# First stage of an eight-layer network: row scales up front, normalisation on ScalarE, two buffers of convolved rows, another order of convolution and lengths

## The edit

The scales of all rows are computed at the beginning in three chains (row 0, rows 1 and 2, rows 3 to 7), into a table with one scale and one shift for each tile. The normalisation moves from VectorE to ScalarE, as an Identity with that scale and shift. `xc` gets two buffers. TensorE turns row b + 1 after the first tile of row b. ScalarE applies the Silu of row b + 1 ahead of taking the last tile of row b. In VectorE's loop `convolve(b + 1)` now stands ahead of `lengths(b - 1)`. The loops are unrolled.

```diff
-        xc = sb("xc", [P, KC, SEQ])
+        xc = sb("xc", [P, 2, KC, SEQ])
-        x_scale = sb("x_scale", [P, 2, TPB])
+        x_scale = sb("x_scale", [P, 6, NT])
...
         @block.tensor
-            def row(b, last=False, more=True):
+            def row(b):
                 pe.wait_ge(xc_ready, b + 1)
                 for j in range(TPB):
                     wait_from(pe, tile_read, 3 * (TPB * b + j - 1))
...
-                    if j == 1 and not last:
+                    if j == 0 and b + 1 < BATCH:
                         turn_input(b + 1)
...
         @block.scalar
+            def normalise(b):
+                part = [n for n, end in enumerate(PARTS) if b < end][0]     # PARTS = (1, 3, BATCH)
+                act.wait_ge(scales_ready, part + 1)
+                wait_from(act, turned, b)
+                for j in range(TPB):
+                    t = TPB * b + j
+                    last = act.activation(xn[:, j, :], core.X[:, t, :], ACT.Identity, bias=x_scale[:, 5, t:t + 1], scale=x_scale[:, 0, t:t + 1])
+                last.then_inc(xn_ready, 1)
...
-            def row(b, last=False, more=True):
-                wait_from(act, tile_ready, TPB * b)
+            def bend(b):
+                wait_from(act, tile_ready, TPB * (b - 1))
                 for k in range(KC):
                     act.wait_ge(conv_ready, KC * b + k + 1)
-                    done = act.activation(xc[:, k, :], conv[:, k, :], ACT.Silu)
+                    done = act.activation(xc[:, b % 2, k, :], conv[:, k, :], ACT.Silu)
                 done.then_inc(xc_ready, 1)
...
+            normalise(0)
+            act.wait_ge(loaded, 16 * 4)
+            act.wait_ge(consts, 2)
+            copy_input(0)
+            normalise(1)
+            bend(0)
+            for b in range(BATCH):
                 for j in range(TPB):
+                    if j == TPB - 1 and b + 1 < BATCH:
+                        bend(b + 1)
+                    take(b, j)
+                    if j == 0 and b + 1 < BATCH:
+                        copy_input(b + 1)
+                    if j == 1 and b + 2 < BATCH:
+                        normalise(b + 2)
...
         @block.vector
-            def front_rms(b):
...
+            def scales(first, end):
+                own = slice(TPB * first, TPB * end)
+                for t in range(own.start, own.stop):
+                    chain.mark(dve.bn_stats(core.row_stats[:, t, :], core.X[:, t, :]))
+                chain.wait()
+                for t in range(own.start, own.stop):
+                    chain.mark(dve.bn_aggr(core.row_mv[:, t, :], core.row_stats[:, t, :]))
+                chain.wait()
+                y, v, half, scratch, y2, shift = (x_scale[:, i, own] for i in range(6))
+                mean, var = core.row_mv[:, own, 0], core.row_mv[:, own, 1]
+                chain.mark(dve.tensor_scalar(v, var, LN_EPS, None, ALU.add))
+                rsqrt(dve, chain, y, v, half, scratch)
+                chain.link(dve.tensor_tensor(v, y, y, ALU.mult))
+                chain.link(dve.tensor_tensor(v, v, var, ALU.mult))
+                chain.link(dve.tensor_scalar(v, v, 1e-6, None, ALU.add))
+                rsqrt(dve, chain, y2, v, half, scratch)
+                chain.link(dve.tensor_tensor(y, y, y2, ALU.mult))
+                dve.scalar_tensor_tensor(out=shift, in0=mean, scalar=-1.0, in1=y, op0=ALU.mult, op1=ALU.mult).then_inc(scales_ready, 1)
...
-            def row(b, last=False, more=True):
-                if not last:
-                    convolve(b + 1)
-                lengths(b)
-                if more:
-                    dve.wait_ge(turned, b + 2)
-                    front_rms(b + 2)
-                chain.restart()
...
+            scales(0, PARTS[0])
+            dve.wait_ge(core.x_loaded, 16)
+            scales(PARTS[0], PARTS[1])
+            dve.wait_ge(loaded, 16 * 4)
+            convolve(0)
+            scales(PARTS[1], PARTS[2])
             chain.restart()
-            rows_but_two(dve, row)
+            for b in range(BATCH):
+                if b + 1 < BATCH:
+                    convolve(b + 1)
+                if b > 0:
+                    lengths(b - 1)
+                chain.restart()
+            lengths(BATCH - 1)
```

More of the change, by code:

```diff
@@ L242, in delta_project @@
     QK = 2 * DIM
+    PARTS = (1, 3, BATCH)
     with ExitStack() as ctx:
@@ L258, in delta_project @@
         pq = ps("pq", [P, 2, 2, SEQ])
-        loaded, consts = sem("loaded"), sem("consts")
+        loaded, consts, scales_ready = sem("loaded"), sem("consts"), sem("scales_ready")
         xn_ready, turned, xs_ready, conv_ready, xc_ready = (sem(n) for n in ("xn_ready", "turned", "xs_ready", "conv_ready", "xc_ready"))
@@ L285, in row @@
                         for k in range(KC):
-                            done = pe.matmul(pq[:, j % 2, half, 0:hi - lo], xc[:, k, j * P:(j + 1) * P], w[:, k, lo:hi],
+                            done = pe.matmul(pq[:, j % 2, half, 0:hi - lo], xc[:, b % 2, k, j * P:(j + 1) * P], w[:, k, lo:hi],
                                              start=k == 0, stop=k == KC - 1)
                     done.then_inc(tile_ready, 1)
-                    if j == 1 and not last:
+                    if j == 0 and b + 1 < BATCH:
                         turn_input(b + 1)
@@ L293, in _ @@
             pe.wait_ge(loaded, 16 * 4)
-            rows_but_two(pe, row)
+            for b in range(BATCH):
+                row(b)
         @block.scalar
         def _(act):
-            act.wait_ge(loaded, 16 * 4)
-            act.wait_ge(consts, 2)
+            def normalise(b):
[6 more added lines that the diff above has]
+                last.then_inc(xn_ready, 1)
             def copy_input(b):
@@ L306, in copy_input @@
                 last.then_inc(xs_ready, 1)
-            def row(b, last=False, more=True):
-                wait_from(act, tile_ready, TPB * b)
+            def bend(b):
+                wait_from(act, tile_ready, TPB * (b - 1))
                 for k in range(KC):
                     act.wait_ge(conv_ready, KC * b + k + 1)
-                    done = act.activation(xc[:, k, :], conv[:, k, :], ACT.Silu)
+                    done = act.activation(xc[:, b % 2, k, :], conv[:, k, :], ACT.Silu)
                 done.then_inc(xc_ready, 1)
-                for j in range(TPB):
[L315 to L325, removed]
@@ new lines, in take @@
+            def take(b, j):
+                act.wait_ge(tile_ready, TPB * b + j + 1)
+                heads = slice(HEADS * b, HEADS * (b + 1))
+                for c in range(3):
+                    src = pq[:, j % 2, c // 2, c % 2 * DIM:c % 2 * DIM + DIM].rearrange("p (h e) -> p e h", e=HD)
+                    act.activation(qkv[:, j, c * HD:(c + 1) * HD, heads], src, ACT.Copy).then_inc(qk_ready if c == 1 else tile_read, 1)
+                for c in range(2):
+                    at = DIM + c * HEADS
+                    done = act.activation(gates[:, j, c, heads], pq[:, j % 2, 1, at:at + HEADS], ACT.Sigmoid,
+                                          bias=gate_bias[:, c:c + 1])
+                done.then_inc(tile_read, 1)
@@ L326, in row @@
+            normalise(0)
[5 more added lines that the diff above has]
+            for b in range(BATCH):
+                for j in range(TPB):
+                    if j == TPB - 1 and b + 1 < BATCH:
+                        bend(b + 1)
+                    take(b, j)
+                    if j == 0 and b + 1 < BATCH:
                         copy_input(b + 1)
-            copy_input(0)
-            rows_but_two(act, row)
+                    if j == 1 and b + 2 < BATCH:
+                        normalise(b + 2)
@@ L339, in row @@
                 wait_from(pool, qk_done, b)
-                own = qkv[:, :, 0:2 * HD, bass.ds(HEADS * b, HEADS)]
+                own = qkv[:, :, 0:2 * HD, HEADS * b:HEADS * (b + 1)]
                 pool.tensor_tensor(sq[:, :, :, :], own, own, ALU.mult).then_inc(sq_ready, 1)
-            row(0)
-            with pool.Fori(1, BATCH) as b:
+            for b in range(BATCH):
                 row(b)
@@ L389, in lengths @@
                 for c in range(2):
-                    part = qkv[:, :, c * HD:(c + 1) * HD, bass.ds(HEADS * b, HEADS)]
+                    part = qkv[:, :, c * HD:(c + 1) * HD, HEADS * b:HEADS * (b + 1)]
                     scale = norm[:, 0, :].rearrange("p (j c h) -> p j c h", j=TPB, c=2)[:, :, c, :]
@@ L393, in lengths @@
                 last.then_inc(qk_done, 1)
-            def row(b, last=False, more=True):
-                if not last:
-                    convolve(b + 1)
-                lengths(b)
-                if more:
-                    dve.wait_ge(turned, b + 2)
-                    front_rms(b + 2)
-                chain.restart()
             dve.wait_ge(core.first_loaded, 16)
-            front_rms(0)
+            scales(0, PARTS[0])
+            dve.wait_ge(core.x_loaded, 16)
+            scales(PARTS[0], PARTS[1])
             dve.wait_ge(loaded, 16 * 4)
```

(8 more changed lines are left out.)

## What the kernel has to compute

```python
xn = layernorm(x)                                     # outer layer norm
xn = xn * rsqrt(mean(xn * xn) + 1e-6) * norm1_w       # rms norm
xc = silu(causal_depthwise_conv(xn, conv_w) + conv_b) # 4 taps along the tokens
q = l2norm((xc @ wq).reshape(b, t, 16, 16))           # the lengths of 16 heads
k = l2norm((xc @ wk).reshape(b, t, 16, 16))
v = (xc @ wv).reshape(b, t, 16, 16)
beta, alpha = sigmoid(xc @ wb), sigmoid(xc @ wa + 4.0)
# then: the gated delta rule over q, k, v, beta, alpha (the next stage)
```

## The kernel as it stood

| | before |
|---|---|
| median of 3 runs | 6318.42 us (6309.97 to 6319.09) |
| profiled execution: own time, span | 6320.28 us, 6318.4 us |
| busy over the span: PE, DVE, ACT, POOL | 70%, 71%, 46%, 46% |
| mean granted TensorE clock over the span | 0.842 of full speed |
| 66 to 88 us: PE, DVE, ACT, POOL busy, granted clock | 14.24, 15.88, 10.13, 3.60 us, 0.81 |
| 88 to 110 us: the same | 10.29, 12.13, 6.22, 3.60 us, 0.66 |

### One profiled run, no edit

How to read it: one execution, slowest core, us unless ns; L and a number is a source line. 1 busy time by engine, 2 the same in 40 slices (tenths; PEclk the granted TensorE clock), 3 DMA queues, 4 the chain that set the end, 5 groups by cost and what they waited for, 6 DMA issues and landing times. The chain is left out here.

```text
span 6318.4 us, 67988 instructions
## 1 busy us (share of the span) xinstructions
PE 4405.5 (70%) x19653; PEld 2305.4 (36%) x19852; DVE 4502.8 (71%) x10079; ACT 2937.1 (46%) x5784; POOL 2911.4 (46%) x2104
## 2 busy tenths in 40 slices
PE   4400000798867889888889986399388887688887
PEld 2200000455532333333333332266143433344444
DVE  6699999454166999999999997512676665355554
ACT  3222222113426666666666662344144444387783
POOL 1289898102236888788788875112311110200001
PEclk7655555898878999999999999599598988699997
DMA  1200000001532444444444444323322221243431
GB/s 32 80 0 0 1 0 0 16 0 53 153 101 97 142 139 145 139 149 142 150 143 147 148 142 136 104 80 89 95 71 70 73 65 30 42 75 65 74 51 34
DMA packets 287925, 517.22 MB, mean 82 GB/s; under 512 B 36785, under 2 KB 196978, under 8 KB 287314
## 3 DMA queue, kind: packets, MB, share of 16 engines
q1 hardware_dynamic: 262226, 466.80, 25.4%
q0 software_dynamic: 12288, 33.57, 1.7%
q10 hardware_dynamic: 13056, 12.59, 0.6%
HBM read 428.56 MB, written 84.28 MB: 81 GB/s over the span
## 5 line engine op out<-in xcount | busy, mean ns | idle before, releaser
L1873 POOL TENSOR_TENSOR scans_G<-scans_G,scans_Cs 128x1024 f32<-128x1024 f32 x512 | 1223.3, 2393 | 361.4 <-DVE scans_G L1949 358.1
L1949 DVE TENSOR_TENSOR_SCAN scans_G<-scans_dA,scans_B 128x1024 f32<-128x1024 f32 x512 | 1169.3, 2284 | 57.5 <-ACT scans_dA L1723 5.6
L1571 PE MATMUL scans_py<-scans_G,ident 128*128 128x512 f32 x2048 | 987.7, 605 | 7.5 <-POOL scans_G L1873 4.8
L1723 ACT ACTIVATE scans_dA<-scans_delta,scans_A 128x511 f32<-128x511 f32 x1024 | 669.3, 717 | 254.7 <-DVE scans_G L1949 253.2
L1941 DVE TENSOR_TENSOR scans_B<-scans_B,scans_du 128x1024 f32<-128x1024 f32 x512 | 617.7, 1207 | 4.0 <-PE scans_B L1559 2.3
L1571 PEld LDWEIGHTS scans_py<-scans_G,ident 128*128 128x128 f32 x2048 | 391.3, 193 | 369.9 <-issue 284.2
L1559 PE MATMUL scans_B<-scans_parts,scans_pick 128*128 128x512 bf16 x940 | 292.2, 386 | 228.8 <-DVE scans_G L1949 223.1
L3297 DVE CUSTOM_DVE_ANT_0 causal_prob<-causal_far,causal_pscore 128x384 f32<-128x384 f32 (+3 forms) x512 | 243.5, 485 | 279.1 <-PE causal_pscore L3060 270.2
L480 PE MATMUL scan_pk<-ident,qkv 64*128 64x64 f32 x384 | 51.9, 317 | 542.9 <-ACT scan_kqv L508 509.9
L525 ACT ACTIVATE scan_seen<-scan_states 128x1024 f32<-128x1024 f32 x128 | 131.0, 1024 | 617.6 <-DVE scan_states L637 470.9
L2822 ACT ACTIVATE lsh_prob<-lsh_pscore,lsh_top 128x512 f32<-128x512 f32 x256 | 175.7, 686 | 449.5 <-DVE lsh_top L2901 448.6
(11 more groups left out here) (502 smaller groups left out, 10361.7 us busy)
## 6 DMA issues: line engine op xcount, KB each, us to landing
scans_Cs<-c_rows SPq DMA_DIRECT2D x512, 512.0 KB, 3.7
lsh_stack<-lsh_query_parts SPq DMA_DIRECT2D x256, 128.0 KB, 3.1
causal_stack<-qk_parts SPq DMA_DIRECT2D x256, 128.0 KB, 6.7
lsh_others<-lsh_angles SPq DMA_DIRECT2D x64, 256.0 KB, 4.3
sorted_x<-scan_blank SPq DMA_DIRECT2D x2, 6144.0 KB, 28.9
moe_xs<-sorted_x SPq DMA_DIRECT2D x48, 256.0 KB, 3.2
moe_sorted_y<-moe_ys ACTq DMA_DIRECT2D x48, 256.0 KB, 3.7
qk_parts<-causal_parts SPq DMA_DIRECT2D x24, 512.0 KB, 4.5
```

The source lines that it names most:

```text
L1571: done = pe.matmul(py[:, c % 2, :], core.ident[:, :], G[:, s % REUSE, i, :], start=False, stop=q == NQ - 1 and i == Q - 1)
L1723: done = act.activation(dA[:, s % RING, i, 1:], delta[:, p, c, 1:], ACT.Exp, scale=A[:, side(b), c, Q * q + i:Q * q + i + 1])
L1873: pool.tensor_tensor(G[:, s % REUSE, :, :], G[:, s % REUSE, :, :], Cs[:, s % RING, :, :], ALU.mult).then_inc(hc_ready, 1)
L1949: dve.tensor_tensor_scan(flat(G[:, s % REUSE, :, :]), flat(dA[:, s % RING, :, :]), flat(B[:, s % 2, :, :]), 0.0, ALU.mult, ALU.add).then_i ...
```

## Timing with the edit

Change in run time: -1.3%.

| | before | after |
|---|---|---|
| median, 4 runs each, same chip | 6316.88 us (6309.97 to 6319.09) | 6231.44 us (6227.62 to 6237.76) |
| ratio, 95% interval | | 0.9867 [0.9852, 0.9882] |
| span of the profiled execution | 6318.4 us | 6225.8 us |
| first work of the next stage | 267.1 us | 193.3 us |
| first product of row 2, of row 7 | 76.1, 238.6 us | 65.2, 156.7 us |

The program is 85 us faster in the medians. The first stage ends 73.8 us earlier. Nothing behind it was changed. The profiled span is 92.6 us shorter, 18.8 more than the stage gives, and 16.7 of these lie in the last layer at another clock, as the last experiment shows.

What follows compares the result with a forecast made beforehand. A ring of engines, not one engine, bounds the first stage. Rows 2 to 6 save 83 us, the head nothing, the tail gives back 1 or 2: about 82 us less, 6236 us, range 6217 to 6257.

Steps and rivals of the forecast that it cites:

- The three terms of the sum: First stage: rows 2 to 6 save 83 us, the head nothing, the tail gives back 1 or 2; about 82 us less.
- the rows: First stage, rows 2 to 6: five rows save 33.0 - 16.3 us each, 83 us in all.
- the tail: End of the first stage: squares and two lengths in series give back 1 or 2 us.
- the head: Before row 2: scales cost VectorE 10 and 15 us, eating what rows 0 and 1 gain; row 2 starts near 76 us.
- the ring: First stage: a cycle across engines, not one engine, bounds a 33.0 us row; the change takes out 9.1 us.
- The row: First stage: a row falls from 33.0 to about 16.3 us, VectorE keeping 15.2 us of work.
- The limit: First-stage row: VectorE sets the pace at about 16.3 us, TensorE close behind at 12 to 16 us.
- The way to no gain: First-stage row: early Silu makes product, squares, lengths, convolution run serially, 35 us a row, about 6330 us; slower given 0.02.

Runs made afterwards that it cites:

- the last experiment: The changed kernel measured once more, unaltered, against the kernel before: 6251.84 us for 6317.24, ratio 0.9908.
- the first part alone: Only scales up front and normalisation on ScalarE, all else as in the kernel before, against that kernel: 6271.14 us for 6328.82, ratio 0.9901.

## Afterwards

### Why the prediction was right about the program and wrong in its parts

The forecast was about 6236 us, 82 us less, all of it from the first stage, and the program took 6231 us. The direction and the cause were right. The three terms of the sum were not: the rows gave 12 us less than forecast and the tail took 6 us more, while the head gave 11 us that were not forecast. The stage gave 73.8 of the 82 us, and 12 us from outside it brought the medians to 85. That the total came so near is luck.

**The main cause.** What made the kernel faster is that the statistics and the normalisation of each row, 9.1 us of small serial operations on VectorE, left the ring that each row went through: normalise, turn, copy, convolve, Silu, products, squares, lengths. The stage ended at 267.1 us before and at 193.3 us after. With the scales up front and the norms on ScalarE alone it ended at 207.6 us, 59.5 of the 73.8 us; with the second buffer and the new order alone at 247.7 us, 19.4 us, since VectorE still held the normalisation and then waited 3.4 us for turning and copying. With the first part alone rows 2 to 6 fell by 12.0 us each, more than the 9.1, because VectorE's waits in a row shrank too (3.5 us for turning and copying and 4 to 5 us for the squares before, 2.0 us and a stretch of 3.3 us after). TensorE's granted clock in these rows rose from 0.71 to 0.83 as well; what that gives by itself, and what the unrolled loops give that both parts kept, was not measured.

**The row.** The forecast was 16.3 us a row with VectorE as the limit; it was 18.3 us on average. The limit was right: VectorE was busy 17.38 of 18 us, and TensorE, estimated at 12 to 16 us, was busy 13.5 to 14.0. The term left out was GpSimd. The new order puts the squares of a row, 3.6 us on GpSimd, right behind the lengths of the row before, and so across the first of the convolution's four taps on VectorE, which took 4.28 us for 1.00. That is 3.3 us a row, and it is a wait for GpSimd: with two buffers for the squares, which then start 0.6 us behind the next row's first product and not 8.1, during the lengths, the tap was back at 1.00 us and an operation of the lengths grew from 0.23 to 2.61 us; with the squares on ScalarE nothing was stretched, a row took 15.0 us and the stage ended at 169.6 us. The forecast had no term for GpSimd in a row: it added up VectorE's operations at the times they take with GpSimd at rest, 15.2 us, although the new order makes the two run side by side, and went from there to 16.3 without giving a reason. These 1.1 us hid a third of the stretch. Rows 2 to 6, from the first product of row 2 to that of row 7, gave 71.0 us where 83 were forecast; 2.5 of the 12 us missing come from taking one row's 33.0 us for five that took 32.5 on average.

The Trainium skill, "SBUF — State Buffer", section "Who interferes with whom", states that VectorE and GpSimd share one pair of ports to SBUF, that one instruction locks it while the other waits, and that this holds for VectorE's tensor_scalar in its two-port modes and for any of its operations with two inputs in SBUF, against a GpSimd instruction that reads SBUF, but not for tensor_reduce. This case agrees, though no row tells in which mode the tensor_scalar ran: a tensor_scalar took 3.89 us for 0.55, a tap with two inputs 4.09 us for 0.75, and the tensor_reduce kept its 3.60 us with squares starting inside it. By that rule the forecast should have charged the overlap of squares and convolution, up to 3.6 us a row.

**The head**, what lies ahead of the first product of row 2. The scales of the first rows were to cost what rows 0 and 1 gain, so that row 2 would start at 76 us. It started at 65.2. The two chains of scales took about what was estimated, 9.2 and 14.3 us of VectorE for 10 and 15, but they put the first product of row 1 back by only 6.3 us (50.4 for 44.1): VectorE had stood idle for 3.8 us of the first chain in the kernel before, and where the second now stands it had normalised row 1. From the first product of row 1 to that of row 2 it took 14.8 us for 32.0. The head gained 10.9 us where nothing was forecast.

**The tail.** It was to give back 1 or 2 us and gave back 8.1: behind the first product of row 7 VectorE had the lengths of three rows to do (rows 5, 6 and 7), one more than before, and the squares of the last two, on one buffer, stood between them, 3.8 us of waiting each.

**Outside the stage.** The forecast had nothing there. The medians of the first comparison differ by 85 us, 12 more than the stage gave, and a second comparison of the same two kernels by 65 us. The last layer took 82.6 or 99.2 us in two profiles of the changed kernel, by TensorE's granted clock, and 99.3 us in that of the kernel before, so a good part of what a single pair of medians shows beyond 74 us is not the change.

**The way to no gain** that was thought of, a row that runs in series again because the Silu stands ahead of the last take (16.8 + 3.6 + 9.9 + 5.3 us, which is 35.6 and not 35), did not come about: the Silu started 0.7 us behind the convolution (at 100.1 us, in the row from 82.9), and TensorE's wait of 4 to 6 us a row for it lay in time in which VectorE was at work.

### What to carry to other kernels

When a change makes two engines run side by side that used to take turns, look for the pair VectorE and GpSimd first: add the GpSimd operation's own time to the VectorE operation that it will meet, and see whether it can be moved against an operation that doesn't wait, such as a tensor_reduce, or to another engine (here the squares outlasted the tensor_reduce, and the operation behind it waited 2.4 us). A chain of small operations in a ring of engines can be worth more than its length on every turn: 9.1 us of it brought 12.0 us a row here. Take it out before buffers are added, since the buffers and the new order alone brought 19 us here and taking out the chain alone 59. And count the tail: work that is put off by a row in the steady state comes due at the end.

### What the runs showed of the hardware that was not expected

A VectorE instruction that waits for GpSimd appears in the trace as busy, not as idle: VectorE's busy time for the 16 first taps rose from 8.0 to 24.5 us with the same instructions. A group's mean hides it (1573 ns), and the shortest, median and longest time of the line show it (535, 545 and 3894 ns). It takes no big operation: one over 4 elements a partition waited 1.8 us.

TensorE's granted clock fell to 0.50, the level of 1.2 GHz, in the last layer right behind a wait of 1.51 us for a copy of ScalarE, and stayed there for the 40 us from 6195 on, of which the engine was busy 33.62. In another execution of the same kernel a wait of 1.63 us at the same place was followed by no fall: 82.6 us for the layer instead of 99.2. The other linear layer, from ScalarE's first copy of turned rows to the start of its last product with the weights, took 88.9 us in some profiles and 104.5 us in others. Nothing that was tried here tells why.
